# A four-layer graph network on eight cores: rebuilt passage from the statistics pass to the layers, other order tables, 338 filler products

## Chip, cores and metric

The kernel runs on the 8 cores of one Trainium2 chip. Its time is the device time of the slowest core in microseconds (us); a lower one is better. Every core gets all of the input and writes the rows of its own four graphs, so no core waits for another.

## The reference

32 graphs of 512 nodes with 256 features pass through four layers, each in the form x = x + layer(relu(layernorm(x)), adj). Cut to what is computed:

```python
# layer 0: graph convolution, batch norm over all 32 * 512 rows
A = adj + eye; dis = A.sum(-1) ** -0.5
out = (dis[:, :, None] * A * dis[:, None, :]) @ (h @ W.T + b)
flat = out.reshape(B * N, H)
flat = (flat - flat.mean(0)) * rsqrt(flat.var(0) + 1e-5) * bn_weight + bn_bias
out = relu(flat) + res_weight * h
# layer 1: 8-head attention masked by adj
out = softmax(where(adj == 0, -inf, Q @ K.T / sqrt(32))) @ V @ Wo.T + bo
# layer 2: neighbour sum and a gated feed-forward
h = silu(rmsnorm((epsilon * x + adj @ x) @ W1 + b1)); out = h @ W2 + b2
# layer 3: 4-head graph attention, e = leaky_relu(e_i + e_j), masked by adj
out = softmax(e) @ (x @ W)
```

The batch norm's mean and variance run over all 32 graphs. So each core computes layer 0 for every graph, and the three other layers for its own four.

## The kernel before

There are three stretches.

**The statistics pass** (`first_pass` on each engine, calls at L534, L724, L853, L1124, L1582). Per graph, about 9.3 us: the adjacency and the features are split into a high and a low part of reduced precision (`at_high`, `at_low`, `hs_high`, `hs_low`), TensorE (PE) takes 48 products of them (`aggregate`, L1526), ScalarE scales the sums into `y_s` (`take_y`, L839), and PE adds y's gram matrix up over all graphs in two banks (`add_gram`, L1537). The four own graphs also store their result, `pre_bn`, and their residual, `x_res`. The weights of later layers are loaded as they are into `raw` and `raw1` at graph 4.

**The passage** (one piece of straight code on each engine behind `first_pass`). ScalarE takes the high parts of five weights (L861, L863) and VectorE the low parts (`weight_lows`, L1146). VectorE copies the gram sums out (L1130 to L1133), PE multiplies them by the weight (L1593, L1597), VectorE multiplies elementwise (L1150) and PE sums the columns (L1603). Twelve small VectorE steps (L1159 to L1179), each waiting for the one before it, make the variance; GpSimd takes its power (`power`, L662); four more steps and four diagonal products (L1189) follow; one PE product spreads scale and shift over all partitions (L1606), and VectorE copies these rows to `bn_rows` (L1192). GpSimd then sets constants (`late_consts`, L642): filler matrix `sel3`, the ones row of `k_parts`, and others.

**The layers** (`second_pass` on each engine, with the table `ORDER`). Each engine's work for the four graphs is a fixed list of named steps with the graph's number, such as `a.nat3:1`. Steps of `p.` and `a.` are layer 1, `b.` layer 2, `b.`/`h.` layer 3. Engines run their lists in order and meet by semaphores only. A graph starts with `p.x1` (VectorE: scale, shift, relu, residual: L1224, L1227, L1230, then statistics), `p.rstd` (GpSimd), `p.norm` (ScalarE, L787), `p.flip` (PE turns it, L1491). Then come queries, keys and values (L1501). `a.nat0` to `a.nat7` are score products (L1667) of which VectorE takes the key maxima in 16 steps `a.max` (L1288, two to a `nat`; the next `nat` writes the same two bank pairs and waits for both). `a.shift` turns the maxima, and only then can the shifted scores `a.scores` follow (L1692). `b.eye` adds the self loops to the diagonal blocks of `b_at` (L1344); `a.edges` makes the mask of `a_at` (L1241).

SyncE (SP) has a list too. It issues each transfer, and behind an issue that waits all others stand: `a.load` (x and residual of a graph, L547, L550), `a.load0` and `a.load1` (the two halves of the adjacency into the one buffer `a_at`, L557), `b.load` (it again into `b_at`, L567), `p.sortkh`, `p.sortkl`, `p.sortqh`, `p.sortql` (8, 4, 8 and 4 copies that regroup keys and queries by head, L591, L603) and `a.putshift` (L610).

`w.first:n` and `w.last:n` on PE are n filler products of `sel3` whose result nobody reads (`keep_warm`, L1852, L1859). There are 154 and 90.

## Time and profile before

| | us |
|---|---|
| median of 3 runs (lowest, highest) | 910.12 (905.06, 913.45) |
| profiled execution, its own time | 906.19 |
| its span, slowest core (core 2) | 904.3 |
| spans of the eight cores | 897.4 to 904.3 |
| mean granted TensorE clock of core 2 | 0.958 |
| busy: PE, VectorE, ScalarE, GpSimd | 816.8, 626.6, 469.3, 378.4 |
| PE's share of the chain that ended last | 73% |

The span runs from the first to the last instruction. The granted clock is a share of 2.4 GHz: 1.00 is 2.4 and 0.50 is 1.2 GHz. In the timeline a row has its start and its duration in us, the engine, the line, the operation, and in brackets how long the engine stood before it and for whom. A filler product and the work behind it both count as busy PE. The statistics pass ends at about 352 us, the passage at 382.

### The profile page before, as it was taken

How to read it: one execution, taken by the hardware profiler on the slowest of the kernel's cores; microseconds unless marked ns; L12 is line 12 of the kernel's file. 1: busy time of each engine (PE TensorE's matmuls, PEld its weight loads, DVE VectorE, ACT ScalarE, POOL GpSimd, SP SyncE). 2: the span in 40 equal slices, each digit the busy share in tenths (PEclk: the TensorE clock that was granted, in tenths of full speed). 3: DMA queues.
4: the chain of work that ended last, by engine and by line, in shares of the span. 5: the costliest groups of instructions: out<-in, count | busy, mean ns of one | idle time of the engine just before them, and what ended most of it. 6: DMA issues, size and time to landing. Idle time of an engine off the chain costs nothing.

```text
span 904.3 us, 13584 instructions; the slowest of 8 cores (897.4 to 904.3 us)
## 1 busy us (share of the span) xinstructions
PE 816.8 (90%) x4829; PEld 663.8 (73%) x4829; DVE 626.6 (69%) x1275; ACT 469.3 (52%) x842; POOL 378.4 (42%) x438
## 2 busy tenths in 40 slices
PE   1999989999999997777998899899998998999987
PEld 1899989999999997554455546666685765778856
DVE  3778777887889774357776749868787759446445
ACT  3667866787788673111751487246732575243120
POOL 3557645775767560500622471217502283023000
PEclk9999989999999999788999899899998999999999
DMA  8548954555546430055017100800045000200000
GB/s 226 163 164 258 228 190 139 179 165 170 195 147 206 136 125 1 1 168 112 0 24 211 47 1 7 201 3 1 1 120 136 1 1 1 71 1 1 24 1 24
DMA packets 55427, 87.08 MB, mean 96 GB/s; under 512 B 4896, under 2 KB 26272, under 8 KB 55360
## 3 DMA queue, kind: packets, MB, share of 16 engines
q1 hardware_dynamic: 55360, 86.21, 32.7%
q8 instruction: 39, 0.64, 0.3%
q14 instruction: 28, 0.23, 0.1%
HBM read 67.25 MB, written 6.29 MB: 81 GB/s over the span
## 4 chain that ended last, share of the span: by engine, by line
PE 73%; DVE 8%; ACT 6%; issue 5%; POOL 4%; DMA 2%; SPq 1%; POOLq 0%; DVEq 0%; ACTq 0%
PE pair L1526 19%; PE bank L1779 6%; PE obank L1537 6%; PE obank L1706 5%; PE bank L1501 4%; PE pair L1501 4%; PE bank L1846 4%; PE bank L1735 3%; PE bank L1537 3%; PE bank L1859 3%; PE bank L1511 3%; DVE minus_max L1288 2%; PE pair L1692 2%; ACT pT L870 2%; PE pair L1667 2%
## 5 line engine op out<-in xcount | busy, mean ns | idle before, releaser
L757 POOL TENSOR_TENSOR pT<-pT,node_edge 128x1024 f32<-128x1024 f32 x32 | 72.5, 2273 | 117.9 <-ACT pT L870 117.9
L1526 PE MATMUL pair<-wqkv_s,q_parts 128*128 128x258 f32 x768 | 98.5, 289 | 2.2 <-DVE wqkv_s L1072 2.2
L1526 PEld LDWEIGHTS pair<-wqkv_s,q_parts 128*128 128x128 f32 x768 | 95.6, 193 | 2.3 <-issue 2.3
L1526 PE MATMUL pair<-w_room,k_parts 128*128 128x258 f32 x768 | 96.8, 286 | 0.0
L839 ACT ACTIVATE y_s<-pair,diag 128x257 f32<-128x257 f32 x128 | 56.7, 466 | 76.4 <-PE pair L1526 76.2
L1288 DVE TENSOR_REDUCE minus_max<-pair 128x2 f32<-128x1024 f32 x64 | 75.6, 1217 | 28.2 <-PE pair L1667 27.9
L1526 PEld LDWEIGHTS pair<-w_room,k_parts 128*128 128x128 f32 x768 | 93.9, 190 | 0.0
L870 ACT ACTIVATE pT<-pair 128x1024 f32<-128x1024 f32 x64 | 64.0, 1024 | 43.3 <-PE pair L1692 26.0
L1537 PE MATMUL obank<-y_s 128*128 128x258 f32 x256 | 80.7, 397 | 0.0
L1277 DVE TENSOR_TENSOR pT<-pT,node_edge 128x1024 f32<-128x1024 f32 x32 | 52.7, 1655 | 35.0 <-ACT pT L870 35.0
L662 POOL TENSOR_TENSOR diag<-diag,minus_half 128x8 f32<-128x8 f32 x32 | 60.3, 1886 | 37.3 <-DVE diag L1057 30.4
L807 ACT ACTIVATE b_at<-hid,diag 128x256 f32<-128x256 f32 x128 | 66.2, 589 | 8.7 <-POOL diag L716 8.7
L1706 PE MATMUL obank<-pT,v 128*64 128x512 f32 x256 | 63.0, 620 | 3.2 <-ACT rden L926 2.0
L1779 PE MATMUL bank<-w_s,hid 128*128 128x256 f32 x256 | 57.8, 383 | 0.0
L1846 PEld LDWEIGHTS bank<-v,p3T 128*128 128x128 f32 x448 | 52.8, 195 | 5.4 <-issue 2.4
L1537 PEld LDWEIGHTS bank<-y_s 128*128 128x128 f32 x256 | 49.6, 194 | 7.4
L1692 PE MATMUL pair<-q_parts,k_parts 97*128 97x512 f32 x128 | 43.9, 447 | 12.0 <-issue 6.9
L1035 DVE BATCH_NORM_STATS2 diag<-hid 128x6 f32<-128x256 f32 x128 | 44.8, 413 | 14.0 <-DMA hid<-in_x 14.0
L1846 PE MATMUL bank<-v,p3T 128*128 128x65 f32 x448 | 53.2, 277 | 0.9 <-DVE p3T L1447 0.9
L1779 PEld LDWEIGHTS bank<-w_s,hid 128*128 128x128 f32 x256 | 48.0, 190 | 8.3 <-issue 2.3
L674 POOL TENSOR_TENSOR d_ve<-d_mv,minus_one 128x4 f32<-128x4 f32 x4 | 0.8, 202 | 127.1 <-DVE d_mv L1027 127.1
L1859 PE MATMUL bank<-sel 128*128 128x512 f32 x154 | 49.5, 460 | 4.2 <-POOL sel L656 4.2
(234 smaller groups left out, 1768.3 us busy)
## 6 DMA issues: line engine op xcount, KB each, us to landing
pT<-in_adjT SPq DMA_DIRECT2D x44, 512.0 KB, 4.6
hid<-in_x SPq DMA_DIRECT2D x32, 512.0 KB, 5.8
p3T<-in_adjT SPq DMA_DIRECT2D x20, 512.0 KB, 4.7
a_at<-in_adjT SPq DMA_DIRECT2D x8, 512.0 KB, 4.8
k_parts<-high_parts SPq DMA_DIRECT2D x32, 128.0 KB, 2.4
b_at<-in_adjT SPq DMA_DIRECT2D x8, 512.0 KB, 6.6
q_parts<-high_parts SPq DMA_DIRECT2D x32, 128.0 KB, 4.2
x_res<-hid SPq DMA_DIRECT2D x4, 512.0 KB, 5.6
```

The source lines that it names most:

```text
L757: nc.gpsimd.tensor_tensor(half, half, node_edge[:, 0:2, :], ALU.mult).then_inc(a_masked[0].sem, 1)
L807: i = nc.scalar.activation(c_hs[:, t, :], c_x[g % ABUF][:, t, :], ACT.Relu, bias=c_shift[:, g % 2, t:t + 1], scale=c_scale[:, g % 2, t:t + 1])
L870: nc.scalar.activation(dst, pair[p][:, :, :], func, **more).then_inc(a_copied[p].sem, 1)
L1288: nc.vector.tensor_reduce(minus_max[:, t * H1 + 2 * two_heads:t * H1 + 2 * two_heads + 2], pair[p][:, :, :], AX.X, ALU.max, negate=True).t ...
L1501: i = nc.tensor.matmul(dst, a(x, k), b(y, k), start=k == 0 and n == 0, stop=k == K - 1 and n == len(PRODUCTS) - 1)
L1526: i = nc.tensor.matmul(agg_sum[t], c_parts[g % 2][:, a, k, t * P:(t + 1) * P], c_hs_parts[g % 2][:, b, k, :], start=k == 0 and n == 0, sto ...
L1537: i = nc.tensor.matmul(gram[k], y[:, k * P:(k + 1) * P], y[:, k * P:YC], start=g == 0 and t == 0, stop=g == G - 1 and t == T - 1)
L1692: i = nc.tensor.matmul(dst[:, b, :], k_parts[0:ROW_SHIFT + 1, h, k * P:(k + 1) * P], q_parts[0:ROW_SHIFT + 1, h, :], start=True, stop=True)
L1706: last = nc.tensor.matmul(obank[2 * DH1 * i:2 * DH1 * (i + 1), :], two_heads[:, DH1 * i:DH1 * (i + 2)], pT[:, i, k, :], start=k == 0, stop ...
L1779: i = nc.tensor.matmul(dst[:, (t % 2) * D:(t % 2 + 1) * D], hid[:, k, t * P:(t + 1) * P], w2_s[:, k, :], start=k == 0, stop=k == KH - 1)
L1846: i = nc.tensor.matmul(dst[:, t * w:(t + 1) * w], probs[:, k, t * P:(t + 1) * P], v3[:, k * H3 + h, :], start=k == 0, stop=k == T - 1)
L1859: nc.tensor.matmul(into, sel3[:, 0, :], sel3[:, :, :].rearrange("p h n -> p (h n)"), start=True, stop=True)
```

## The change

The weights' splits move into the pass. ScalarE and VectorE take one weight each behind graphs 10 and 12, two at graph 31, and the last behind the last aggregation; for that `wv_s` and half of `w1_s` get places beside the pass's buffers (`wqkv_room`, `w1_room`). Most of the late constants are set at the program's start, in front of the pass; the ones in `v1` and `k_parts` are set behind the pass and ahead of the power.

The chain of the batch norm is rearranged. ScalarE copies the first gram bank. Sums that need only the degrees are made first, the bias terms and the mean are ready before the column sums, and two VectorE steps lie between the column sums and the power. Scale and shift are spread apart: ScalarE makes the scale's two diagonals, PE spreads them, and `p.x1` of graph 0 reads the scale straight from the bank; the shift follows, and ScalarE copies both rows. PE has 1, 6 and 20 warming products of full-precision w0 (`warm`) in this stretch. The 44 fillers ahead of `p.flip:0` are gone.

The five order tables are new throughout. Fillers are 212 of `w.first` and 126 of `w.last`.

```diff
+W_AT = (10, 12, G - 1, G - 1, G)
...
+V_AT = 2 * T * YC
...
-BN_VAR = 11
+BN_VAR = 7
...
-w.first:44 p.flip:0 w.first:8 p.q0:0 p.q1:0 p.k0:0 p.k1:0 p.v0:0 p.v1:0 w.first:3 a.nat0:0 w.first:3 a.nat1:0
...
+p.flip:0 w.first:7 p.q0:0 p.q1:0 p.k0:0 p.k1:0 p.v0:0 p.v1:0 w.first:4 a.nat0:0 a.nat1:0 w.first:6 a.nat2:0 w.first:11
...
+a.edges0:0 p.x1:0 p.flipl:0 p.qlow:0 p.klow:0 a.max00:0 a.max01:0 a.max10:0 a.max11:0 b.eye:0 a.max20:0 a.max21:0
...
+a.load0:0 a.load:0 a.load:1 p.sortkh:0 p.sortkl:0 p.sortqh:0 b.load:0 p.sortql:0 a.load1:0 a.putshift:0 p.sortkh:1
...
-        wqkv_s = sb("wqkv_s", P, 3, 2, K, D, dt=f32r)
-        wq_s, wk_s, wv_s = (wqkv_s[:, i] for i in range(3))
+        wqkv_room = sb("wqkv_room", P, V_AT + 2 * K * D, dt=f32r)
+        wq_s, wk_s, wv_s = (wqkv_room[:, at:at + 2 * K * D].rearrange("p (x k d) -> p x k d", x=2, k=K) for at in (0, 2 * K * D, V_AT))
...
-        w1_s = w1_room[:, 0:2 * K * HID].rearrange("p (x k h) -> p x k h", x=2, k=K)
+        w1_s = w1_room[:, 4 * T * YC - 2 * K * HID:].rearrange("p (k x h) -> p x k h", x=2, k=K)
...
+        scale_rows, shift_rows = obank[:, 0:D], bank[1][:, 0:D]
...
-            def late_consts():
...
+            def early_consts():
+                nc.gpsimd.memset(sel3[:, :, :].bitcast(f32), 0.0).then_inc(early.sem, 1)
+                nc.gpsimd.memset(v3[:, :, DH3:DH3 + 1], 1.0).then_inc(early.sem, 1)
+                nc.gpsimd.memset(u_parts[:, :].bitcast(f32), 0.0).then_inc(early.sem, 1)
+                nc.gpsimd.memset(minus_max[:, :], 0.0).then_inc(early.sem, 1)
                 for n, r in enumerate((0, ROW_LOW)):
                     rows = sel3[r:r + H3, :, :]
-                    pool.wait_ge(late.sem, 6 + n)
+                    pool.wait_ge(early.sem, 4 + n)
                     nc.gpsimd.affine_select(out=rows, in_=rows.bitcast(f32), compare_op=ALU.not_equal, fill=1.0, base=0,
-                                            pattern=[[-1, H3], [0, P]], channel_multiplier=1).then_inc(late.sem, 1)
...
+                                            pattern=[[-1, H3], [0, P]], channel_multiplier=1).then_inc(early.sem, 1)
+                pool.wait_ge(early.sem, 6)
+            def late_consts():
+                pool.wait_ge(w_low.sem, 4)
+                nc.gpsimd.memset(v1[:, :, 1, :], 1.0).then_inc(late.sem, 1)
+                pool.wait_ge(late.sem, 1)
+                pool.wait_ge(*c_agg.upto(G - 1, T))
+                nc.gpsimd.memset(k_parts[ROW_SHIFT:ROW_SHIFT + 1, :, :].bitcast(f32), 1.0).then_inc(late.sem, 1)
...
+            early_consts()
             first_pass(pool, [(2, add_eye), (-1, keep_r), (2, spread), (2, chain)])
+            late_consts()
+            pool.wait_ge(late.sem, 2)
             pool.wait_ge(bn_steps.sem, BN_VAR)
             power(bn_c[:, 3, :], bn_c[:, 2, :], K).then_inc(bn_pow.sem, 1)
-            late_consts()
...
+            weights = [(wv_s[:, 0], raw[2]), (w1_s[:, 0, 1], raw1[1]), (wq_s[:, 0], raw[0]), (wk_s[:, 0], raw[1]),
+                       (w1_s[:, 0, 0], raw1[0])]
+            def weight_high(n):
+                def f(g):
+                    if g == W_AT[n]:
+                        if n == 0:
+                            act.wait_ge(w_raw.sem, (3 + K) * 16)
+                        if n >= 2:
+                            act.wait_ge(*c_agg.upto(G - 2, T))
+                        nc.scalar.activation(weights[n][0], weights[n][1], ACT.Copy).then_inc(w_high.sem, 1)
+                return f
+            first_pass(act, [(1, lambda g: at_high(g, 0)), (1, lambda g: at_high(g, 1)), (0, take_y(0)), (0, weight_high(2)),
...
+                             (0, take_y(3)), (0, for_own(own_take(1))), (0, weight_high(0)), (0, weight_high(1))])
             act.wait_ge(*c_agg.upto(G - 1, T))
...
+            weight_high(4)(W_AT[4])
+            act.wait_ge(*y_used.upto(G - 1, T))
+            nc.scalar.activation(gram_s[:, 0, 0:YC], gram[0], ACT.Copy).then_inc(gram_first.sem, 1)
+            act.wait_ge(bn_steps.sem, BN_VAR + 1)
             for k in range(K):
...
+                i = nc.scalar.activation(diag[:, k, :], ident[:, :], ACT.Copy, scale=bn_c[:, 3, k:k + 1])
+            i.then_inc(bn_diag.sem, 1)
+            act.wait_ge(bn_spread.sem, 2)
+            nc.scalar.activation(bn_shift, shift_rows, ACT.Copy).then_inc(bn_rows_in.sem, 1)
+            def keep_scale(g):
+                act.wait_ge(*a_x1_step.upto(g, 1))
+                nc.scalar.activation(bn_scale, scale_rows, ACT.Copy).then_inc(bn_rows_in.sem, 1)
...
+            def weight_low(n):
+                def f(g):
+                    if g == W_AT[n]:
+                        w, src = weights[n]
+                        dve.wait_ge(w_high.sem, n + 1)
+                        nc.vector.tensor_tensor(w[:, 1], src, w[:, 0].bitcast(f32), ALU.subtract).then_inc(w_low.sem, 1)
+                return f
             first_pass(dve, [(2, c_stats), (1, lambda g: at_low(g, 0)), (2, pair_sums), (2, c_mean_var), (2, column_sums),
                              (1, lambda g: at_low(g, 1)), (2, degrees), (1, hs_low), (1, for_own(residual)),
-                             (-1, for_own(own_o(0))), (1, w0_rest), (-1, for_own(own_o(1)))])
...
+                             (-1, for_own(own_o(0))), (1, w0_rest), (-1, for_own(own_o(1))), (0, weight_low(0)),
+                             (0, weight_low(1)), (0, weight_low(2)), (0, weight_low(3))])
...
+            weight_low(4)(W_AT[4])
+            dve.wait_ge(r_total_ok.sem, 1)
+            nc.vector.tensor_copy(r_tot, r_total).then_inc(bn_steps.sem, 1)
+            nc.vector.tensor_scalar(bias_rows, b0c_s, rows, None, ALU.mult)
+            dve.wait_ge(bn_steps.sem, 1)
+            nc.vector.tensor_scalar(cross, b0c_s, r_tot[:, 0:1], rows, ALU.mult, ALU.mult)
+            nc.vector.tensor_scalar(bias_sq, b0c_s, r_tot[:, 1:2], None, ALU.mult).then_inc(bn_steps.sem, 1)
+            dve.wait_ge(*y_used.upto(G - 1, T))
+            nc.vector.tensor_copy(gram_s[:, 1, P:YC], gram[1]).then_inc(gram_rest.sem, 1)
...
+            dve.wait_ge(wy_ok.sem, 1)
+            dve.wait_ge(bn_steps.sem, 2)
+            nc.vector.scalar_tensor_tensor(out=mean, in0=wy[:, :, 1], scalar=rows, in1=cross, op0=ALU.mult, op1=ALU.add)
+            nc.vector.scalar_tensor_tensor(out=bias_sq, in0=wy[:, :, 0], scalar=2.0, in1=bias_sq, op0=ALU.mult,
+                                           op1=ALU.add).then_inc(bn_steps.sem, 1)
+            dve.wait_ge(bn_steps.sem, 3)
+            nc.vector.tensor_tensor(square_, mean, mean, ALU.mult)
+            nc.vector.tensor_tensor(bias_sq, bias_sq, bias_rows, ALU.mult).then_inc(bn_steps.sem, 1)
+            dve.wait_ge(bn_steps.sem, 4)
+            nc.vector.tensor_tensor(total, bias_sq, square_, ALU.subtract).then_inc(bn_steps.sem, 1)
             dve.wait_ge(weights_in.sem, n_loads * 16)
+            dve.wait_ge(bn_steps.sem, 5)
...
+            nc.vector.scalar_tensor_tensor(out=total, in0=q_sum, scalar=rows, in1=total, op0=ALU.mult, op1=ALU.add).then_inc(bn_steps.sem, 1)
             dve.wait_ge(bn_steps.sem, 6)
...
+            nc.vector.tensor_scalar(var, total, 0.0, BN_EPS, ALU.max, ALU.add).then_inc(bn_steps.sem, 1)
...
+                if g == 0:
+                    dve.wait_ge(bn_spread.sem, 1)
+                if g == 1:
+                    dve.wait_ge(bn_rows_in.sem, 2)
+                scale = scale_rows if g == 0 else bn_scale
+                nc.vector.tensor_tensor(a_o[:, :, :], a_o[:, :, :], scale[:, None, :].broadcast_to(wide),
                                         ALU.mult).then_inc(a_x1_step.sem, 1)
                 dve.wait_ge(*a_x1_step.upto(g, 1))
+                if g == 0:
+                    dve.wait_ge(bn_rows_in.sem, 1)
...
+            def warm(n):
+                for _ in range(n):
+                    nc.tensor.matmul(bank[0][:, 0:D], w0_s[:, 0, 0:P], w0_s[:, 1, :], start=True, stop=True)
...
+            nc.tensor.matmul(r_total, ones[:, :], r_sums, start=True, stop=True).then_inc(r_total_ok.sem, 1)
+            warm(1)
+            pe.wait_ge(gram_first.sem, 1)
             nc.tensor.transpose(gram_corner, gram_s[:, 0, P:D], ident[:, :]).then_inc(gram_turned.sem, 1)
-            pe.wait_ge(gram_in.sem, 2)
+            pe.wait_ge(gram_rest.sem, 1)
+            for k, m in ((0, 1), (1, 1), (0, 0)):
+                nc.tensor.matmul(gram_w_sum[:, m, 0:D], gram_s[:, k, m * P:(m + 1) * P], w0_s[:, k, :], start=k == 0, stop=k == K - 1)
+            pe.wait_ge(gram_last.sem, 1)
+            nc.tensor.matmul(gram_w_sum[:, 0, 0:D], gram_s[:, 1, 0:P], w0_s[:, 1, :], start=False, stop=True).then_inc(gram_w_ok.sem, 1)
             for m in range(K):
                 for k in range(K):
-                    i = nc.tensor.matmul(gram_w_sum[:, m, 0:D], gram_s[:, k, m * P:(m + 1) * P], w0_s[:, k, :], start=k == 0, stop=k == K - 1)
-            i.then_inc(gram_w_ok.sem, 1)
-            for m in range(K):
-                for k in range(K):
-                    nc.tensor.matmul(wy_sum[:, 2 * m:2 * m + 2], w0_s[:, k, m * P:(m + 1) * P], gram_s[:, k, D:YC], start=k == 0, stop=k == K - 1)
-            pe.wait_ge(r_in.sem, 3)
-            nc.tensor.matmul(r_total, ones[:, :], r_sums, start=True, stop=True)
+                    i = nc.tensor.matmul(wy_sum[:, 2 * m:2 * m + 2], w0_s[:, k, m * P:(m + 1) * P], gram_s[:, k, D:YC], start=k == 0, stop=k == K - 1)
+            i.then_inc(wy_ok.sem, 1)
             pe.wait_ge(gram_w_in.sem, 1)
             for m in range(K):
                 for k in range(K):
                     i = nc.tensor.matmul(q_sum[:, m:m + 1], gram_w[:, k, m * P:(m + 1) * P], ones[:, 0:1], start=k == 0, stop=k == K - 1)
             i.then_inc(c_sums.sem, 1)
+            warm(6)
+            pe.wait_ge(bn_diag.sem, 1)
+            nc.tensor.matmul(scale_rows, ones[:, :], diag[:, 0:K, :].rearrange("p t n -> p (t n)"), start=True,
+                             stop=True).then_inc(bn_spread.sem, 1)
             pe.wait_ge(bn_steps.sem, BN_VAR + 4)
-            nc.tensor.matmul(obank[:, :], ones[:, :], diag[:, :, :].rearrange("p t n -> p (t n)"), start=True,
+            nc.tensor.matmul(shift_rows, ones[:, :], diag[:, K:T, :].rearrange("p t n -> p (t n)"), start=True,
                              stop=True).then_inc(bn_spread.sem, 1)
-            pe.wait_ge(bn_steps.sem, BN_VAR + 5)
+            warm(20)
+            pe.wait_ge(bn_rows_in.sem, 1)
             pe.wait_ge(w_low.sem, 3 + K)
+            pe.wait_ge(late.sem, 2)
...
```

Three places show the new order. First PE in the passage; `a_xbo` is the gram copy, `att1T` the elementwise product, `row_buf` the degree sums, `sel` the filler matrix, and the turn of graph 0 is the row with `a_xr`. Before:

```order
L1589 MATMUL bank<-ident,a_xbo 128x128
L1593 MATMUL pair<-w_s,a_xbo 128x256 x4
L1597 MATMUL pair<-a_xbo,w_s 128x2 x4
L1599 MATMUL pair<-row_buf,ones 128x2
L1603 MATMUL bank<-ones,att1T 128x1 x4
L1606 MATMUL obank<-diag,ones 128x512
L1859 MATMUL bank<-sel 128x512 x44
L1491 MATMUL pair<-ident,a_xr 128x128 x8
```

After, with `w_s` alone the warming products:

```order
L1639 MATMUL pair<-row_buf,ones 128x2
L1636 MATMUL bank<-w_s 128x256
L1642 MATMUL bank<-ident,a_xbo 128x128
L1645 MATMUL pair<-w_s,a_xbo 128x256 x3
L1647 MATMUL pair<-w_s,a_xbo 128x256
L1650 MATMUL pair<-a_xbo,w_s 128x2 x4
L1655 MATMUL bank<-ones,att1T 128x1 x4
L1636 MATMUL bank<-w_s 128x256 x6
L1659 MATMUL obank<-diag,ones 128x256
L1662 MATMUL bank<-diag,ones 128x256
L1636 MATMUL bank<-w_s 128x256 x20
L1536 MATMUL pair<-ident,a_xr 128x128 x8
```

The 44 fillers ahead of the turn have become twenty warming products, six more stand ahead of the spread of the scale, and scale and shift have a product each.

Second, SP's list for graph 0 of the layers, from the load of its x (`a_o`, `a_xr`) on. Before:

```order
L557 DMA a_at<-in_adjT 128x2x512
L591 DMA k_parts<-high_parts 32x2x512 x8
L547 DMA a_o<-pre_bn 128x1024
L550 DMA a_xr<-x_res 128x1024
L567 DMA b_at<-in_adjT 128x2x512 x2
L603 DMA k_parts<-pT 32x2x512 x4
L591 DMA q_parts<-high_parts 32x2x512 x8
L557 DMA a_at<-in_adjT 128x2x512
L603 DMA q_parts<-pT 32x2x512 x4
```

After:

```order
L558 DMA a_o<-pre_bn 128x1024
L561 DMA a_xr<-x_res 128x1024
L602 DMA k_parts<-high_parts 32x2x512 x8
L614 DMA k_parts<-pT 32x2x512 x4
L602 DMA q_parts<-high_parts 32x2x512 x8
L578 DMA b_at<-in_adjT 128x2x512 x2
L614 DMA q_parts<-pT 32x2x512 x4
L568 DMA a_at<-in_adjT 128x2x512
```

The second half of `a_at` has moved from ahead of all copies to behind them, and the two halves of `b_at` from behind eight copies to behind twenty.

Third, VectorE in graph 0 from the low part of the turned rows (`hT`) on, with the maxima as `minus_max`. Before:

```order
L1249 TENSOR_TENSOR hT<-pair,hT 128x1024
L1241 TENSOR_SCALAR node_edge<-a_at 128x1024
L1267 TENSOR_TENSOR pT<-pair,high_parts 128x1024 x2
L1288 TENSOR_REDUCE minus_max<-pair 128x2 x10
L1241 TENSOR_SCALAR node_edge<-a_at 128x1024
L1288 TENSOR_REDUCE minus_max<-pair 128x2 x6
```

After:

```order
L1294 TENSOR_TENSOR hT<-pair,hT 128x1024
L1312 TENSOR_TENSOR pT<-pair,high_parts 128x1024 x2
L1333 TENSOR_REDUCE minus_max<-pair 128x2 x4
L1389 SCALAR_TENSOR_TENSOR w_s<-ident,eps_s,b_at 128x128 x4
L1333 TENSOR_REDUCE minus_max<-pair 128x2 x2
L1286 TENSOR_SCALAR node_edge<-a_at 128x1024
L1333 TENSOR_REDUCE minus_max<-pair 128x2 x10
```

The four products into `w_s` from `b_at` are `b.eye` of graph 0. They stand behind four maxima; before, they stood behind all sixteen and the whole of graph 0's masks. The second mask has moved from behind ten maxima to behind six.

## Rows read from the trace of the kernel before

**Rows 1.** Stretches of the passage, TensorE alone: length, busy (records), granted clock, DMA.
```profile
353.00:359.00 6.00, 4.13 (x27) 1.00 0.00 0
361.00:373.00 12.00, 5.27 (x10) 0.50 0.00 1
375.00:382.00 7.00, 7.00 (x32) 1.00 0.01 2
```
**Rows 2.** Timeline of the passage: start, duration, engine, line, operation, idle before it.
```profile
353.46 2.00 PE L1593 MATMUL pair<-w_s,a_xbo 128*128 128x256 f32 x8 [0.38 <-DVE a_xbo L1133]
...
356.57 1.05 PE L1603 MATMUL bank<-ones,att1T 128*128 128x1 f32 x8
...
361.04 0.69 POOL L662 TENSOR_TENSOR bn_c<-bn_c,minus_half 128x2 f32<-128x2 f32 x1 [11.35 <-DVE bn_c L1179]
...
362.35 1.12 DVE L1189 TENSOR_SCALAR diag<-ident,bn_c 128x128 f32<-128x128 f32 x4
...
363.53 2.08 PE L1606 MATMUL obank<-diag,ones 128*128 128x512 f32 x2 [5.91 <-DVE diag L1189]
363.69 3.51 POOL L652 MEMSET k_parts<- 1x4096 f32 x1
...
366.37 1.23 DVE L1224 TENSOR_TENSOR a_o<-a_o,bn_rows 128x1024 f32<-128x1024 f32 x1
367.35 2.31 POOL L656 TENSOR_SCALAR_AFFINE_SELECT sel<-sel 4x512 fp32r<-4x512 f32 x2
...
369.80 12.41 PE L1859 MATMUL bank<-sel 128*128 128x512 f32 x44 [4.20 <-POOL sel L656]
...
374.50 2.08 ACT L787 ACTIVATE a_xr<-a_o,a_sh,a_rs 128x256 f32<-128x256 f32 x4 [21.61 <-POOL a_sh L679]
...
382.06 1.03 PE L1491 MATMUL pair<-ident,a_xr 128*128 128x128 f32 x8
```
**Rows 3.** Stretches of the layers, TensorE alone.
```profile
382.00:458.00 76.00, 62.56 (x251) 0.87 0.34 83
458.00:562.00 104.00, 93.30 (x423) 0.93 0.23 61
562.00:904.00 342.00, 315.15 (x1675) 0.97 0.16 39
```
**Rows 4.** Timeline of the program's start, GpSimd.
```profile
7.34 1.26 POOL L685 TENSOR_TENSOR pT<-pT,ident 128x512 f32<-128x512 f32 x1 [5.38 <-DMA pT<-in_adjT]
```
**Rows 5.** Timeline of the load queue in graph 0 of the layers.
```profile
386.05 0.38 SPq L557 DMA_DIRECT2D a_at<-in_adjT  x1
392.44 5.25 SPq L591 DMA_DIRECT2D k_parts<-high_parts  x8
...
398.85 1.11 SPq L567 DMA_DIRECT2D b_at<-in_adjT  x2
400.01 2.85 SPq L603 DMA_DIRECT2D k_parts<-pT  x4
402.90 6.22 SPq L591 DMA_DIRECT2D q_parts<-high_parts  x8
...
412.74 2.53 SPq L603 DMA_DIRECT2D q_parts<-pT  x4
```
**Rows 6.** Issue to landing, loads into b_at, then loads into a_at.
```profile
DMA to landing us min/median/max: 4.0/6.0/8.2
...
DMA to landing us min/median/max: 3.7/4.4/4.8
```
**Rows 7.** Timeline of VectorE in the layers.
```profile
399.30 2.36 DVE L1288 TENSOR_REDUCE minus_max<-pair 128x2 f32<-128x1024 f32 x2 [0.97 <-PE pair L1667]
...
419.11 2.36 DVE L1288 TENSOR_REDUCE minus_max<-pair 128x2 f32<-128x1024 f32 x2 [0.64 <-PE pair L1667]
...
463.74 1.13 DVE L1344 SCALAR_TENSOR_TENSOR w_s<-ident,eps_s,b_at 128x128 f32<-128x128 f32 x4
...
489.04 0.69 DVE L1241 TENSOR_SCALAR node_edge<-a_at 128x1024 bf16<-128x1024 f32 x1 [2.36 <-DMA a_at<-in_adjT]
```

266 lines of the change are left out of this document (112 added, 154 removed).

## The prediction

> **What bounds the kernel now.** I read the page first, then the chain that ended last, then stretches and timelines. Products on TensorE (PE) make up 73% of the chain. In the statistics pass PE hardly waits, so a handful of conversions more on the other engines there costs little. The passage differs: between 353 and 373 us PE is busy for less than half the time, and its granted clock goes from 1.00 (2.4 GHz) to 0.50 (1.2 GHz) once it has stood [rows 1]. The timeline shows the path [rows 2]: the column sums end at 357.62, GpSimd's power starts at 361.04 and ends at 361.73, the first graph's scaling starts at 366.37, its normalisation ends at 376.58, and only at 382.06 does PE begin that graph's turn, because 44 filler products stand ahead of it. In the layers, 522 us, PE is idle for 51.0 us, and the reduced clock costs up to 27.5 more (0.13 x 76 + 0.07 x 104 + 0.03 x 342) [rows 3]. The first graph of the layers has nothing beside it; every wait there moves the end.
>
> **The passage.** The gram chain up to the column sums keeps its products. Its end moves by some 0.3 us, to 357.3, since the corner and the elementwise product no longer share VectorE with the weight splits. From there to the power the trace has 3.42 us (361.04 - 357.62), two large splits and twelve small steps. Two steps are left, some 0.2 us each with their hand-overs, so about 0.5. The power's 0.7 stays. From its end to the scaling the trace has 4.64 us (366.37 - 361.73). What is left is one small step, 0.2; two diagonal products on ScalarE, which the trace does not show there (VectorE took 1.12 for four, so 0.6 for two; between 0.4 and 1.0); and one PE product of half the old width at full clock. That product is 0.46 at the pace of the four gram products (2.00 for four, with their tail), some 0.65 with hand-over; the old one took 2.08 at the lower clock [rows 2]. PE is the later party: its six warming products, 6 x 0.46 = 2.8, run from 357.3 to 360.1, while the diagonals are ready at 359.4. The scaling then starts at 360.8, 5.6 us sooner. Shift rows and their copy hide behind it (1.23). Scaling to normalisation keeps its 10.2 us, so a_h is ready at 371.0. The twenty warming products cost 20 x 0.46 = 9.2 and end at 370.4, just inside. The late k_parts memset, 3.5 us, now stands before the power, but starts at 350 and ends near 354. So the first turn starts at 371.0 and not at 382.06: **minus 11.0 us**, from -12 to -8 by those bounds.
>
> What is moved into the pass: the constants set early end the program's GpSimd prelude later. After the power the old late set ran from 361.73 to 369.66, 7.9 us, of which 3.5 stay late [rows 2]: at most 4.4 us, and GpSimd stood 5.38 us for its first load [rows 4]. Nothing. Splits inside the pass: 0 to +1.5, taken as 0, since ScalarE and VectorE wait for PE in every turn of it.
>
> **The first graph's key maxima: a new wait.** The load queue works in order, and its order has changed. Before, both halves of a_at and then b_at were called for early [rows 5]. Now b_at stands behind twenty copies and the second half of a_at behind four more, while VectorE's add of the self loops, which needs b_at, has moved up behind the fourth key maximum; before, it came after all sixteen, at 463.74 [rows 7]. Count from the start of the turn, F (382.06 before). K copies are issued from F+10.4 [rows 5]. Eight take 5.3, four 2.9, eight 6.2: b_at is called at F+24.8, its second half at F+25.4. Loads into b_at took 4.0 to 8.2 us to land, median 6.0 [rows 6], so it is there at F+31.4 (29.4 to 33.6). VectorE is through its fourth maximum at F+19.6 (401.66) [rows 7] and stands 11.8 us. Then: 1.1 for the add, 2.4 for two maxima, F+34.9. The second half of a_at, called for at F+28.5 and landing in 4.4, is there by F+33.3; 0.7 for the mask. Ten maxima are left: five pairs of 2.36 with four gaps of 0.64 (full clock) to 0.97 [rows 7], 14.4 to 15.7. The last ends at F+50.0 to F+51.3; before, at 421.47, F+39.4. That is 10.6 to 11.9; with the bounds of landing 8.6 to 14.1. I take the middle at the median landing: **plus 11.3 us**. Nothing hides it, since PE's shift transpose, the scores and all of the layers wait for the last maximum. PE spends the stand on fillers or idle.
>
> The Trainium skill, in "DMA: Bandwidth & Descriptors" (Anatomy of one DMA), puts a transfer at about 2 us fixed plus bytes over 436 GB/s, and says that the semaphore wait stays on the issuing sequencer. By that rule the two halves together would need some 4.4 us, an estimate, and this term would be about 1.6 us smaller; the trace's median of 6.0 us is in a crowded queue, and it decides.
>
> **Graph 1.** The wait of 2.36 us for a_at at 489.04 goes, as the mask is asked for later [rows 7]. But the low K copies and all Q copies of graph 1 now queue behind three loads of a_at, the last released by that later mask: sixteen issues at 0.65 us, 10.4, against some 12 us of maxima and shift. Between -2.4 and +2; I take **-1**.
>
> **Fillers.** In the layers there are 338 in place of 200 (154 + 90 less the 44). 32 records fill 7.00 us at full clock, 0.22 us each; the 12 of the 44 before them took 5.3, 0.44 each [rows 1, 2]. 138 more are 30 us of PE time against 78.5 us of idle and clock loss [rows 3]. Where the tables put them into waits they cost nothing and hold the clock up; where the wait is shorter than the group they push real work back. Bounds: -5 (a sixth of the clock loss back, nothing pushed) to +15 (half of it pushed). I take one tenth, **+3**, as PE's idle share is larger in the stretches that get most of them (13.4 and 10.7 us idle up to 562 us).
>
> **Sum.** -11.0 + 11.3 - 1 + 3 = +2.3 us. The profiled execution took 906.19 us (span 904.3 and 1.9 around it), so 908.5. The median of the runs shown, 910.12, lies 3.9 above the profiled one; on its scale the forecast is 912.4 us. A measurement of this kernel tells about 1% (9.1 us) from no change.
>
> **Rivals.** *The stand does not happen*: b_at is there in time, or the maxima have slack. Then -11.0 - 1 + 0 to 3, about -10: 900. For it: the passage's gain is made of plain rows. Against it: the queue's issues follow one another without overlap [rows 5].
> *Fillers push real products back* (the slower side): one mechanism, PE's in-order queue, in the scores of graphs 0 and 1 and in the stretch after 562, where PE is 92% busy. With half of the 138 on the path it is +15 instead of +3, so 924. It decides from 45 of them on (9.8 us). For it: 109 of them lie behind the second turn. Against it: 0.97 and 0.93 of clock leave something to win back.
> *The passage stays at the lower clock*: the 26 warming products then take 0.88 each, 23 us, and the turn starts no sooner than 381: minus 1 instead of minus 11, 922. Against it: the clock stood at 1.00 through 353 to 359 with 4.13 of 6 us busy [rows 1], and the gaps are now shorter.
>
> **How the numbers follow.** Forecast 0.55, with a range of its own from 904 to 921; no stand 0.18; fillers 0.20; clock 0.07. Half of the no-stand case and little else is faster by over 1% (below 901.0): 0.17. Slower by over 1% (above 919.2): most of the filler and clock cases and an eighth of the forecast's: 0.25. The rest, 0.58, is within 1%. The range 900 to 923 takes in the no-stand case down to its centre and reaches toward the slower two.
>
> **What would show it.** Right: the turn of graph 0 starts near 371; the granted clock stays 1.00 from 353 on; VectorE waits 10 to 14 us for a load into b_at in front of the self-loop add; from turn to shift transpose it is 50 us and not 39.5; PE's busy time in the layers rises by some 25 us or less. Wrong: the self-loop add without a wait (then it is faster), a clock of 0.50 near 362, or a longer layers part with no stand in it (fillers).

## The result and the profile after

The changed kernel is slower: the ratio of its time to that of the kernel before is 1.028, with a 95% interval from 1.019 to 1.038. The two comparable runs took 936.97 and 932.39 us, against a median of 908.93 for the kernel before; that is some 26 us. In its other two runs the four cores of one die had a lower granted clock and took longer; the comparison leaves those out. The forecast was 912.4 us with a range up to 923, so it missed by about 23 us in the difference (+26 and not +2.3).

The profiled execution took 936.97 us, span 934.9 on core 4, the slowest. The page, part 1 and the group of the w.first fillers:

```profile
PE 836.3 (89%) x4979; PEld 685.2 (73%) x4979; DVE 622.2 (67%) x1271; ACT 471.9 (50%) x847; POOL 377.8 (40%) x438
...
L1919 PE MATMUL bank<-sel 128*128 128x512 f32 x212 | 63.9, 432 | 0.0
```

Stretches of the changed kernel, TensorE (PE) alone, columns as in [rows 1, 3]; the first row answers to [rows 1], the last three to [rows 3]:

```profile
353.00:359.00 6.00, 6.00 (x37) 1.00 0.00 1
...
369.00:462.00 93.00, 66.73 (x277) 0.85 0.26 63
462.00:568.00 106.00, 98.05 (x466) 1.00 0.23 55
568.00:935.00 367.00, 328.82 (x1742) 0.96 0.16 39
```

In the passage the clock stays at 1.00 and PE is busy. The part behind it took 566 us on this core, and 522 before. Where these went is read best from the starts of a few PE products that stand in both kernels. The table is worked out from the timelines of all eight cores, each entry the median over the cores. The first column is the start of the turn of graph 0 (p.flip:0), each other the time from the landmark to its left. "shift" is the shift transpose of a graph, "turn" its p.flip, "flip3" b.flip30 (the input of its layer 3), "spread" b.spread, each with the graph's number.

```
                   turn0 shift0 turn1 shift1 turn2 flip3:0 shift2 turn3 flip3:1 shift3 spread2 flip3:2 spread3 flip3:3  end  all from turn0
before             377.7  39.6  36.6  49.7   36.5   37.5   18.8   47.6   41.2   21.3   35.3    43.1    38.1    36.1   40.4   522.3
changed            365.9  50.3  38.9  48.2   40.8   41.6   17.6   44.6   54.6   21.1   35.9    49.4    38.8    36.3   40.3   558.3
e1_store_early     367.2  50.9  38.8  48.3   41.7   41.6   17.6   44.6   44.0   18.2   35.9    50.5    38.8    36.4   40.4   547.4
e2_b_at_early      369.0  40.2  39.1  48.3   41.1   41.6   17.6   44.6   54.6   19.2   35.9    49.4    38.8    36.3   40.4   547.7
e3_both_moves      367.9  38.8  39.0  48.2   40.7   41.6   17.6   44.6   44.0   18.9   35.9    49.5    38.8    36.3   40.4   535.1
e4_passage_alone   366.0  39.9  36.6  49.8   36.5   37.4   18.8   47.6   41.1   21.3   35.2    43.1    38.1    37.4   40.3   524.1
e10_no_fillers     366.5  41.2  40.5  50.8   41.1   37.8   18.3   47.6   41.6   21.1   35.3    43.1    40.6    43.8   57.5   560.8
```

The first turn is 11.8 us earlier, the layers 36.0 us longer, the span 24.0 us longer (medians 925.3 and 901.3). Two stretches hold 24 of the 36: the first, up to the shift of graph 0 (+10.7), and from the turn of graph 3 to the input of graph 1's layer 3 (+13.4). A third holds 6.3 (b.spread:2 to graph 2's layer 3), a fourth 4.3 (the shift of graph 1 to the turn of graph 2), a fifth 4.1 (from there to graph 0's layer 3); the one before the turn of graph 3 gives 3.0 back.

Timeline of the passage of the changed kernel, in answer to [rows 2]:

```profile
355.35 1.05 PE L1655 MATMUL bank<-ones,att1T 128*128 128x1 f32 x8
...
357.04 0.70 POOL L676 TENSOR_TENSOR bn_c<-bn_c,minus_half 128x2 f32<-128x2 f32 x1 [4.59 <-DVE bn_c L1221]
...
357.97 0.69 ACT L894 ACTIVATE diag<-ident,bn_c 128x128 f32<-128x128 f32 x2 [6.59 <-DVE bn_c L1223]
...
358.93 0.59 PE L1659 MATMUL obank<-diag,ones 128*128 128x256 f32 x2
...
359.64 1.22 DVE L1267 TENSOR_TENSOR a_o<-a_o,obank 128x1024 f32<-128x1024 f32 x1 [0.19 <-PE obank L1659]
...
367.07 2.07 ACT L803 ACTIVATE a_xr<-a_o,a_sh,a_rs 128x256 f32<-128x256 f32 x4 [6.69 <-POOL a_sh L693]
...
369.28 1.06 PE L1536 MATMUL pair<-ident,a_xr 128*128 128x128 f32 x8 [0.69 <-ACT a_xr L803]
```

The power starts 0.64 us behind the column sums, the scaling 1.9 us behind the power's end (4.64 before), and the turn comes right behind the normalisation, where 44 fillers stood before.

Timelines of graph 0, VectorE and then SyncE's queue, in answer to [rows 7, 5]:

```profile
386.23 2.36 DVE L1333 TENSOR_REDUCE minus_max<-pair 128x2 f32<-128x1024 f32 x2 [0.68 <-PE pair L1725]
401.95 1.14 DVE L1389 SCALAR_TENSOR_TENSOR w_s<-ident,eps_s,b_at 128x128 f32<-128x128 f32 x4 [13.37 <-DMA b_at<-in_adjT]
...
405.49 0.69 DVE L1286 TENSOR_SCALAR node_edge<-a_at 128x1024 bf16<-128x1024 f32 x1
...
420.20 2.36 DVE L1333 TENSOR_REDUCE minus_max<-pair 128x2 f32<-128x1024 f32 x2 [1.02 <-PE pair L1725]
```

```profile
379.67 5.25 SPq L602 DMA_DIRECT2D k_parts<-high_parts  x8
...
387.54 5.09 SPq L602 DMA_DIRECT2D q_parts<-high_parts  x8
392.67 1.14 SPq L578 DMA_DIRECT2D b_at<-in_adjT  x2
...
397.17 0.74 SPq L568 DMA_DIRECT2D a_at<-in_adjT  x1
```

VectorE stands 13.37 us ahead of the self-loop add (L1389), on a load that was called for at 392.67. On the other seven cores it stands 9.6 to 11.9 us.

Timelines of the changed kernel behind the turn of graph 3, VectorE and then SyncE's queue:

```profile
681.55 0.86 DVE L1508 SCALAR_TENSOR_TENSOR x<-bank,rden,x 128x64 f32<-128x64 f32 x4
682.32 0.68 DVE L1286 TENSOR_SCALAR node_edge<-a_at 128x1024 bf16<-128x1024 f32 x1
...
703.55 0.69 DVE L1427 TENSOR_TENSOR x<-bank,x_mid 128x512 f32<-128x512 f32 x1 [15.31 <-issue]
```

```profile
673.20 5.12 SPq L602 DMA_DIRECT2D k_parts<-high_parts  x8
683.03 0.37 SPq L568 DMA_DIRECT2D a_at<-in_adjT  x1
683.45 1.78 SPq L578 DMA_DIRECT2D b_at<-in_adjT  x2
685.27 3.37 SPq L614 DMA_DIRECT2D k_parts<-pT  x4
688.75 5.35 SPq L602 DMA_DIRECT2D q_parts<-high_parts  x8
694.14 0.60 SPq L588 DMA_DIRECT2D out<-x  x1
```

This stand of 15.31 us was in no term of the forecast. L1427 is b.x30:1, layer 2's residual sum of graph 1, and it writes `x_out`. It waits until graph 0's result has left that buffer (h.store:0, the transfer `out<-x`). VectorE finished that result at 682.4, with h.head3:0 (the rows at 681.55). In the old table h.store:0 stands right behind p.sortkh:3. In SyncE's new table it stands behind a.load1:3, b.load:2, p.sortkl:3 and p.sortqh:3. The first of these waits for VectorE's own mask a.edges0:3 (L1286 at 682.32, ending at 683.0; the load is issued at 683.03). Then come two loads into b_at and twelve copies, and the store goes out at 694.14, 11.7 us later than it could, and lands 9.4 us after that. On this core the profile finds no releaser for the idle time and calls it "issue": the wait must be looked for in the code of the line. On the other cores the same line stands 11.1 to 13.5 us, and on three of them (1, 3 and 6) the profile names the store `out<-x`.

### The profile page after: what moved, and what is told of

Its sections match the earlier page's. It is cut to its first block, busy times and chain, and to the rows that moved or that the text cites. A ratio compares the mean times of both kernels' runs of the same rounds, so it can differ in the third digit from the quotient of the medians.

```text
span 934.9 us, 13889 instructions; the slowest of 8 cores (920.7 to 934.9 us)
## 1 busy us (share of the span) xinstructions
PE 836.3 (89%) x4979; PEld 685.2 (73%) x4979; DVE 622.2 (67%) x1271; ACT 471.9 (50%) x847; POOL 377.8 (40%) x438
## 4 chain that ended last, share of the span: by engine, by line
PE 70%; DVE 8%; issue 6%; SPq 4%; POOL 4%; DMA 4%; ACT 3%; POOLq 0%; DVEq 0%; ACTq 0%
PE pair L1571 16%; PE obank L1766 6%; PE obank L1582 5%; PE bank L1839 5%; PE bank L1906 4%; PE bank L1919 4%; PE bank L1546 4%; PE pair L1752 3%; PE pair L1546 3%; PE bank L1795 3%; PE bank L1582 3%; PE bank L1556 2%; DVE minus_max L1333 2%; SPq L602 2%; PE bank L1611 2%
## 5 line engine op out<-in xcount | busy, mean ns | idle before, releaser
L1571 PE MATMUL pair<-wqkv_room,q_parts 128*128 128x258 f32 x768 | 98.6, 289 | 2.2 <-DVE wqkv_room L1111 2.2
L1571 PEld LDWEIGHTS pair<-wqkv_room,q_parts 128*128 128x128 f32 x768 | 95.7, 194 | 2.3 <-issue 2.3
L1322 DVE TENSOR_TENSOR pT<-pT,node_edge 128x1024 f32<-128x1024 f32 x32 | 47.3, 1491 | 39.6 <-ACT pT L909 39.6
L1919 PE MATMUL bank<-sel 128*128 128x512 f32 x212 | 63.9, 432 | 0.0
L1839 PE MATMUL bank<-w_s,hid 128*128 128x256 f32 x256 | 57.5, 382 | 0.1
L803 ACT ACTIVATE p3T<-x,d_sh,d_rs 128x256 f32<-128x256 f32 x16 | 8.3, 589 | 92.2 <-POOL d_sh L693 92.2
L1582 PEld LDWEIGHTS bank<-y_s 128*128 128x128 f32 x256 | 49.3, 193 | 7.5
L1919 PEld LDWEIGHTS bank<-sel 128*128 128x128 f32 x212 | 41.6, 205 | 17.4 <-issue 9.3
```

The lines of the kernel that those rows point to most:

```text
L1571: i = nc.tensor.matmul(agg_sum[t], c_parts[g % 2][:, a, k, t * P:(t + 1) * P], c_hs_parts[g % 2][:, b, k, :], start=k == 0 and n == 0, sto ...
L1582: i = nc.tensor.matmul(gram[k], y[:, k * P:(k + 1) * P], y[:, k * P:YC], start=g == 0 and t == 0, stop=g == G - 1 and t == T - 1)
L1839: i = nc.tensor.matmul(dst[:, (t % 2) * D:(t % 2 + 1) * D], hid[:, k, t * P:(t + 1) * P], w2_s[:, k, :], start=k == 0, stop=k == KH - 1)
L1919: nc.tensor.matmul(into, sel3[:, 0, :], sel3[:, :, :].rearrange("p h n -> p (h n)"), start=True, stop=True)
```

## The experiments

In the tables below a move of an entry is shown as its neighbourhood before and after. "Both moves" means e3. Ratios are to the kernel before, with a 95% interval; the changed kernel has 1.028.

**e1_store_early.** SyncE's table, store ahead of the load:

```diff
-p.sortkh:3 a.load1:3 b.load:2 p.sortkl:3 p.sortqh:3 h.store:0 p.sortql:3
+p.sortkh:3 h.store:0 a.load1:3 b.load:2 p.sortkl:3 p.sortqh:3 p.sortql:3
```

> The changed kernel with one entry of the SyncE table moved: h.store:0 stands behind p.sortkh:3, ahead of a.load1:3, and no longer behind p.sortqh:3. Theory S (output store): in the changed kernel VectorE stood 15.3 us (core 4; 11.1 and 11.4 on cores 0 and 5) ahead of the residual add of graph 1's layer 2 (L1427), because x may not be overwritten until graph 0's result is stored, and the store is queued behind a load of a_at that VectorE releases itself late. The wait should fall to under 4 us, and the time by 10 to 14 us: ratio to the kernel before about 1.015 instead of 1.028, and the stretch from the turn of graph 3 to the transpose of graph 1's layer 3 input 40 to 46 us instead of 54 to 57. Theory F (fillers and the order on TensorE): the stand only covers work that TensorE does anyway, and the time falls by less than 3 us, ratio 1.025 or more.

Measured: 1.0105 (1.0031 to 1.0178), 921.72 us. From turn 3 to flip3:1 it is 44.0 us instead of 54.6. SyncE and VectorE there (slowest core):

```profile
681.37 0.39 SPq L586 DMA_DIRECT2D out<-x  x1
```

```profile
681.26 0.69 DVE L1284 TENSOR_SCALAR node_edge<-a_at 128x1024 bf16<-128x1024 f32 x1
...
688.23 0.68 DVE L1425 TENSOR_TENSOR x<-bank,x_mid 128x512 f32<-128x512 f32 x1
```

The residual sum (688.23) starts without a wait. Theory S holds: 10.9 us of layers come from the place of one entry in a table.

**e2_b_at_early.** SyncE's table:

```diff
-a.load:1 p.sortkh:0 p.sortkl:0 p.sortqh:0 b.load:0 p.sortql:0 a.load1:0 a.putshift:0
+a.load:1 a.load1:0 b.load:0 p.sortkh:0 p.sortkl:0 p.sortqh:0 p.sortql:0 a.putshift:0
```

> The changed kernel with a.load1:0 and b.load:0 moved in the SyncE table to directly behind a.load:1, ahead of the copies of keys and queries. Theory as predicted (stand for b_at, priced at 11.3 us): VectorE's wait ahead of the self-loop add of graph 0 (13.4 us on core 4, 10.6 on cores 0 and 5) goes to 0 to 1 us; the turn of graph 0 to its shift transpose takes 40 to 43 us instead of 53.5; the time falls by 9 to 13 us: ratio 1.014 to 1.018. Rival (given back): the time falls by less than 4 us, as graph 1's transfers and the stand for the output store in graph 1's layer 2 take over. Since the later stand depends on when VectorE releases a_at, it should stay as long as it is (11 to 15 us) and the gain should arrive whole.

Measured: 1.0111 (1.0016 to 1.0207). Turn 0 to shift 0 is 40.2 us instead of 50.3, the layers are 10.6 us shorter, and the later stand stays (54.6). The predicted stand is there with the predicted size.

**e3_both_moves.**

> Both moves in the SyncE table together. Theory S plus the stand for b_at as two independent terms: minus 20 to minus 27 us against the changed kernel, so the time is that of the kernel before within 0.8 per cent (ratio 0.995 to 1.008). Theory F: the sum of both is under 14 us, ratio 1.013 or more.

Measured: 0.9971 (0.9938 to 1.0004), 911.0 us. The layers shorten by 23.2 us, against 10.9 and 10.6 for the single moves: the two stands are independent and together they hold 23.2 of the 36.0 us that the layers grew by; with them gone the passage's gain covers the rest.

**e4_passage_alone.** The changed program with the old tables:

```diff
 "tensor"
-w.first:44 p.flip:0 w.first:8
+p.flip:0 w.first:8
 "scalar"
-p.norm:0 p.flipc:0
+p.norm:0 p.rows:0 p.flipc:0
```

> The new passage and the splits inside the pass, with the five order tables of the kernel before (without the 44 fillers ahead of p.flip:0, and with the step that keeps the scale rows behind p.norm:0). The prediction's passage term is minus 11.0 us (minus 12 to minus 8): the turn of graph 0 starts at 369 to 372 us instead of 382, the rest of the layers keeps its 522 us, ratio 0.987 to 0.991. Rival (the gain is given back in graph 0, because loads, copies or the mask come later relative to the turn): turn at 370, but turn to shift transpose grows from 39.5 to over 43 us and the ratio is 0.994 or more.

Measured: 0.9865 (0.9807 to 0.9923), 899.4 us. First turn at 366.0, layers 524.1 us: the passage's 11.7 us arrive but for 1.8. Its interval lies below 1, so it beats both kernels, by some 1.3% over the kernel before, and no other version here is measurably faster.

**e5_tables_alone.** The kernel before with the new tables (w.first:44 ahead of p.flip:0 kept).

> The kernel before (its old passage, its splits, its 44 fillers ahead of p.flip:0) with the five order tables of the changed kernel. If the passage is worth 12.3 us wherever it stands, as it was with the old tables, the ratio is about 1.028 + 0.013 = 1.041, so 37 us slower than before. Rival: part of the tables' loss is made by the new passage (loads of graph 0 come later relative to a turn that is early): then the old passage hides some of the stand for b_at, and the ratio is 1.025 to 1.033.

Measured: 1.0398 (1.0355 to 1.0441); layers 561.3 us. The passage is worth 0.0117 of the ratio with the new tables and 0.0135 with the old: passage and tables add up.

**e17_self_loops_late.** VectorE's table of the changed kernel, the waiting step moved and not the load:

```diff
-a.max11:0 b.eye:0 a.max20:0 a.max21:0 a.edges1:0 a.max30:0
+a.max11:0 a.max20:0 a.max21:0 a.edges1:0 a.max30:0
...
-a.max70:0 p.x1:1
+a.max70:0 b.eye:0 p.x1:1
```

> The changed kernel with b.eye:0 moved in VectorE's table behind a.max70:0, so that the self-loop add is no longer in front of the key maxima; SyncE's table as changed. If the stand were b_at's alone, the time falls by 10 to 13 us (ratio 1.015 to 1.018), as when the loads were moved. Theory of the covered wait: the mask of the second half (a.edges1:0, behind the sixth maximum) needs the second half of a_at, which is called for 3.7 us after b_at and lands in 4.4 us; VectorE then stands about 8 to 11 us there in place of the 10.6 for b_at, and the ratio is 1.025 to 1.029.

Measured: 1.0271 (1.0217 to 1.0326); turn 0 to shift 0 51.5 us. VectorE, core 5:

```profile
399.19 0.69 DVE L1284 TENSOR_SCALAR node_edge<-a_at 128x1024 bf16<-128x1024 f32 x1 [10.93 <-DMA a_at<-in_adjT]
...
416.71 1.13 DVE L1387 SCALAR_TENSOR_TENSOR w_s<-ident,eps_s,b_at 128x128 f32<-128x128 f32 x4
```

The self-loop add now waits for nothing (416.71), but the mask L1284 waits 10.93 us for a_at. Two loads were late, and the first wait covered the second. A stand is only gone if everything behind it in both queues is there.

**e10_no_fillers.** The program of e4 with all 200 w.first and w.last entries taken out of TensorE's table.

> The new passage with the old tables, and all 200 filler products of the layers left out (w.first and w.last). Scaling 138 of 338 away in the changed tables left the layers as long as they were, so theory N (fillers here win back as much clock as they cost): ratio 0.983 to 0.991, the mean granted clock falls by 0.01 to 0.03. Rival C (the clock they hold is needed): the clock falls below 0.93 and the ratio is 0.995 or more. Rival P (pure cost): ratio under 0.982.

Measured: 1.0308 (1.0287 to 1.0329), 938.42 us against e4's 899.4. Stretches of e10 and then of e4, TensorE, core 5; the second row of each runs from flip3:3 to the end:

```profile
369.00:445.00 76.00, 42.45 (x154) 0.66 0.35 83
...
876.00:934.00 58.00, 41.89 (x164) 0.56 0.03 9
```

```profile
369.00:445.00 76.00, 61.95 (x255) 0.89 0.34 83
...
847.00:888.00 41.00, 31.41 (x197) 0.98 0.04 14
```

Without fillers the granted clock of the first stretch is 0.66 and not 0.89, that of the last 0.56 and not 0.98, and the layers grow by 36.7 us: 17.2 of them behind flip3:3 (57.5 instead of 40.3) and 8.9 in the two stretches ahead of it. So the 200 fillers cost nothing on balance; they are worth 4% of this kernel. The Trainium skill, in "TensorE: Matmul & The Clock Gate" (Part 1), says that the array's default state is the throttled one and that activity releases it; these rows agree.

**e7_fewer_fillers.** Both moves, 338 fillers scaled to 200, group by group.

> Both moves in the SyncE table, and the 338 filler products scaled to 200, group by group (212 and 126 become 110 and 90), all else in place. As predicted (a tenth of the 138 on the path, +3 us): the time falls by 1 to 5 us, ratio 0.992 to 0.996. Rival (half of them push real work): it falls by 10 us or more, ratio 0.986 or less. Second rival (they hold the clock up): it rises, ratio over 0.999, and the mean granted clock falls below 0.97.

Measured: 1.0044 (1.0017 to 1.0071), slower than e6 on the same chip (0.9974, 0.9945 to 1.0002) and than e3. The mean clocks of its cores are 0.953 to 0.967, where e3's are 0.973 to 0.984. The 138 extra fillers gain some 4 to 7 us in these tables (3.6 in the median of the layers, 0.7% of the ratio); on balance they don't cost 3. Both sides can be seen: with fewer fillers the two stretches between the shift of graph 1 and flip3:0 are 2.6 us shorter than in e3 (39.9 and 39.8, not 40.7 and 41.6), but the two behind spread3 are 5.5 us longer (37.6 and 44.6, not 36.3 and 40.4).

**e13_more_fillers and e16_early_more.** The old tables with fillers scaled to 338, or with the groups of graphs 0 and 1 doubled.

> The new passage with the old tables, their 200 fillers scaled group by group to 338 (110 and 90 become 212 and 126), nothing else. The step of the prediction (138 more cost 3 us, between -5 and +15) would give 0.9865 + 0.003 = 0.990. Theory N (what they cost they win back in clock): 0.984 to 0.991, mean granted clock up from 0.965 to 0.975 or more. Rival P (beyond 200 they only push): 0.994 or more.

> The new passage with the old tables, and only the w.first groups ahead of p.flip:2 (graphs 0 and 1) doubled: 109 more fillers, where the granted clock is 0.83 to 0.95 and TensorE waits most. Theory N: the clock there goes to 0.95 or more, the stretch from the first turn to the turn of graph 2 (161.7 us) shortens by 0 to 3 us, ratio 0.983 to 0.987. Rival P: it grows by 5 us or more, ratio 0.992 or more.

Measured: 0.9897 (0.9849 to 0.9944) and 0.9883 (0.9842 to 0.9924), beside e4's 0.9865 on another chip: no difference can be told. Layers are 525.8 and 526.5 us, against 524.1. In the old tables the gain of fillers is used up at 200. There too they do both: from the turn to the shift of graph 0 it takes 42.1 and 42.7 us and not 39.9, and from the turn to the shift of graph 1 47.7 and 48.1 and not 49.8.

**e12_no_warming.** The program of e4 without two lines:

```diff
-            warm(6)
...
-            warm(20)
```

> The new passage with the old tables, and without the 6 and the 20 warming products. With them gone TensorE stands from about 357 us to the scale product and from there 8 us to the first turn. Theory of the prediction (they hold the clock): the granted clock reads 0.50 around 365 to 375, the turn is no earlier than 368, and the first graph's queries, keys and values at half clock cost 3 to 7 us: ratio 0.990 to 0.994. Rival: the scale product, no longer behind six warming ones, comes 0.5 to 1 us sooner and the clock recovers at once: ratio 0.984 to 0.988.

Measured: 0.9899 (0.9875 to 0.9923), median span 894.7 against 891.3. The granted clock from 352 to 369, core 5:

```profile
352.00:369.00 17.00, 5.78 (x30) 0.59 0.00 0
```

It is 0.59 and not 1.00, and turn 0 to shift 0 takes 41.6 us and not 39.9. The direction is as expected, the size (3 us) at its lower end, and the intervals of the two kernels overlap.

**e11_keep_44.** The tables of e4 with w.first:44 ahead of p.flip:0.

> The new passage with the old tables, and the 44 fillers ahead of p.flip:0 kept. The twenty warming products end near 368.8 us at full clock, so 44 more at 0.22 us take 9.7 us and the first turn starts at 378 us instead of 369: ratio 0.9865 + 0.0100 = 0.996 to 0.998; the shorter chain alone is then worth only 3 to 4 us, and dropping the fillers the rest. Rival: they start earlier and overlap the scaling, and cost under 4 us, ratio 0.991 or less.

Measured: 909.27 and 905.69 us, two runs and no ratio. In the profile the first turn stands at 377.0 (median), 11.0 later than e4's and 0.7 earlier than before (377.7). TensorE ahead of it, core 5:

```profile
356.79 8.80 PE L1632 MATMUL bank<-w_s 128*128 128x256 f32 x40
365.24 10.38 PE L1915 MATMUL bank<-sel 128*128 128x512 f32 x44
```

The twenty warming products and the 44 fillers stand one behind the other, 19.2 us in all, and only the two together hide the gain. The 44 without the twenty were not tried; by these rows they would end near 367 on this core (an estimate). So e11 shows that the 44 must go when the warming products come, and not how much the shorter chain is worth without them.

**The rest of the new tables' loss: e6, e8, e9, e15, e18.** With both moves the layers still take 535.1 us, 12.8 more than before. Each of these changes e3's tables at one place: h.head3:1 and b.edges:2 ahead of a.div1:3 (e6), a.load:2 ahead of a.load0:1 (e8), w.last:10 and w.last:6 behind b.spread:2 out (e9), 26 of 27 fillers between p.flip:2 and b.flip30:0 out (e15), and e9 with a.scores71:3 and a.scores70:3 ahead of h.values20:1 (e18).

> Both moves in the SyncE table, and in VectorE's table h.head3:1 and b.edges:2 ahead of a.div1:3, as in the kernel before (a.div1:3 waits 5.7 to 6.9 us for a broadcast of reciprocals in graph 3's attention, and the store of graph 1, which b.x30:2 waits for, is behind it). Theory S again (the second, smaller stand for an output store, 7.0 us on core 4): the stretch from b.spread2 to the transpose of graph 2's layer 3 falls from 49.5 to 43 to 45 us and the time by 4.5 to 7 us, ratio 0.990 to 0.992. Rival: a.div1:3 itself is late then and its product Wo waits, under 2 us gained: ratio 0.995 or more.

> Both moves in the SyncE table, and a.load:2 ahead of a.load0:1, so that the residual of graph 2 is not queued behind the three loads of a_at and sixteen copies of graph 1. VectorE's wait of 4.2 us for it ahead of p.x1:2 should go. If it is on the path, the stretch from the shift transpose to the turn of graph 2 (40.7 us) and the time fall by 2 to 4 us, ratio 0.993 to 0.995. Rival: TensorE is busy with the scores of graph 1 and fillers there and turns graph 2 no sooner, within 1 us, ratio 0.996 to 0.998.

> Both moves in the SyncE table, and the two filler groups w.last:10 and w.last:6 that stand between b.spread:2 and b.out20:2 taken out (322 fillers left). Theory G (the fillers' own guard): w.last writes the second pair of banks and so waits until ScalarE has read all of graph 3's scores; TensorE stood 3.83 us for that, and the sixteen then ran at 0.35 us each, 5.7 us, with the products h.values30:1 and b.out2 of graph 2 behind them. The stretch from b.spread:2 to the transpose of graph 2's layer 3 (49.5 us) falls by 5 to 9 us and the ratio by 0.006 to 0.009, to about 0.990. Rival: a.values30:3 waits for the same softmax anyway and b.out2 for VectorE, and less than 2 us is gained, ratio 0.995 or more.

> Both moves in the SyncE table, and of the 27 fillers between p.flip:2 and b.flip30:0 in TensorE's table (27 against 1 there in the old one) all but one taken out. With both moves the stretch from the turn of graph 2 to the transpose of graph 0's layer 3 is 41.6 us against 37.4 with the old tables, at a granted clock of 1.00 against 0.94. Theory push: 26 x 0.22 = 5.7 us leave the queue, the clock gives 1 to 2 back, the stretch is 37 to 39 us and the time falls by 3 to 4.5 us, ratio 0.992 to 0.994. Rival: the next wait takes the time over (VectorE or ScalarE bound), under 1.5 us, ratio 0.996 or more.

> Both moves in the SyncE table, w.last:10 and w.last:6 out, and a.scores71:3 and a.scores70:3 ahead of h.values20:1 in TensorE's table (they stood behind h.values20:1 and h.values21:1, 3.7 us of products). The stretch from b.spread:2 to the transpose of graph 2's layer 3 is 43.1 us in the kernel before, 49.5 with both moves, 47.0 without the sixteen fillers. Theory (the last softmax of graph 3 is late by the order of the scores): it falls to 43.5 to 45 us and the ratio is 0.991 to 0.994. Rival (VectorE's a.div1:3 ahead of h.head3:1 and b.edges:2, or the store of graph 1 behind them, sets it): it stays at 46 to 48 us, ratio 0.995 or more.

Measured: 0.9974 (0.9945 to 1.0002), 1.0017 (0.9994 to 1.0039), 1.0031 (0.9979 to 1.0083), 1.0004 (0.9980 to 1.0029) and 0.9994 (0.9966 to 1.0022). None is told from e3. The stretch from b.spread:2 to flip3:2 (43.1 before, 49.5 in e3) is 49.9 in e6, 47.0 in e9 and 50.6 in e18. TensorE in e6 (core 5), with the guarded fillers L1917:

```profile
748.24 0.47 PE L1893 MATMUL bank<-u_parts,sel 128*128 128x512 f32 x1 [0.28 <-DVE x L1506]
752.54 4.04 PE L1917 MATMUL pair<-sel 128*128 128x512 f32 x10 [3.83 <-ACT pT L907]
756.51 1.94 PE L1764 MATMUL obank<-pT,v 128*64 128x512 f32 x8
...
762.17 1.68 PE L1917 MATMUL pair<-sel 128*128 128x512 f32 x6
```

The fillers wait 3.83 us for ScalarE's reads of the bank that they write, and run for 5.7 us. In e9 they are gone, and the same place reads so on core 0 and then on core 5:

```profile
748.12 3.38 PE L1764 MATMUL obank<-pT,v 128*64 128x512 f32 x8 [2.79 <-ACT rden L963]
...
753.36 1.94 PE L1764 MATMUL obank<-pT,v 128*64 128x512 f32 x8
```

```profile
756.40 2.68 PE L1764 MATMUL obank<-pT,v 128*64 128x512 f32 x8 [2.79 <-ACT rden L963]
...
762.61 3.68 PE L1764 MATMUL obank<-pT,v 128*64 128x512 f32 x8
```

The granted clock (fourth number) on core 0, on core 5, and on core 3:

```profile
748.00:750.00 2.00, 1.88 (x6) 0.50 0.00 0
752.00:754.00 2.00, 2.00 (x17) 1.00 0.00 0
```

```profile
758.00:760.00 2.00, 2.00 (x9) 0.50 0.02 4
764.00:766.00 2.00, 2.00 (x6) 0.50 0.00 0
```

```profile
757.00:774.00 17.00, 17.00 (x57) 0.51 0.00 1
```

The stand of 2.79 us is the same on all eight cores, and on all eight the clock falls to 0.50 at it. What differs is how long it stays there: some 3 us on cores 0, 6 and 7, whose stretches are 44.4 to 44.6 us, 7 on core 1 (46.2), 10 on cores 4 and 5 (47.8), 14 on core 2 (48.7), and 17 on core 3 (51.2), although TensorE is busy throughout. In e3, with the fillers in place, it is 3 to 7 us and the stretch is 49.3 to 50.7 on every core. So the sixteen fillers cost some 5 us where the clock comes back soon, and give them back on the cores where it would not; the slowest of eight cores is one of those. VectorE in e6 and in e18, core 5:

```profile
775.74 0.69 DVE L1425 TENSOR_TENSOR x<-bank,x_mid 128x512 f32<-128x512 f32 x1 [5.52 <-DMA out<-x]
779.59 0.69 DVE L1425 TENSOR_TENSOR x<-bank,x_mid 128x512 f32<-128x512 f32 x1 [3.16 <-PE bank L1837]
```

```profile
772.83 0.86 DVE L1506 SCALAR_TENSOR_TENSOR x<-bank,rden,x 128x64 f32<-128x64 f32 x4
...
783.36 1.29 DVE L1425 TENSOR_TENSOR x<-bank,x_mid 128x512 f32<-128x512 f32 x2 [8.54 <-DMA out<-x]
```

In e6 the second result store holds it up for 5.52 us, with PE's products late besides (3.16 more). In e18 the scores come sooner, and VectorE waits 8.54 us for the same store. From these rows it looks as if, whichever is mended, another sets the time: e6, e9 and e18 mend one or two of three. That is argued and not shown, as all three together were not tried. In e15 the stretch itself shortened by 2.0 us and the next, to the shift of graph 2, took 1.2 back. In e8 the stretch to the turn of graph 2 is 0.8 us shorter, but the one ahead of it, to the shift of graph 1, 4.8 us longer; VectorE's wait for the residual is gone there (4.20 us on core 5 in e3), but a_at, whose loads now stand behind the moved one, is 3.71 us late for the mask (0.65 in e3).

## Why the prediction was wrong

**Passage, minus 11.0: right.** Measured minus 11.8 us at the first turn (medians), and minus 12.3 in the ratio of e4 (minus 10.0 in the medians of the spans). The single steps were near: column sums to power 0.64 (0.5), power's end to scaling 1.9 (2.3 by the prediction's instants), clock 1.00 throughout. The rival of a lower clock did not happen. Its price of ten us was that of the 26 warming products at half pace, and no run shows it: e12 lets the clock fall by leaving them out, and the lower clock behind them costs 3 us.

**Constants and splits moved into the pass, 0: right.** The column sums start at 352.0 us in the changed kernel and at 352.1 in the one before (medians of the cores).

**Stand for b_at, plus 11.3: right in place, mechanism and size.** Plus 10.7 us; VectorE waits 9.6 to 13.4 us (11.8 predicted). The rival without a stand falls. One thing was not seen: the statement that a_at's second half is there by then was true only because the stand for b_at came first (e17). On core 4 b_at was released 9.3 us after its call, and the prediction's instants have 6.6 us for that. The Trainium skill's rule from "DMA: Bandwidth & Descriptors" (Anatomy of one DMA) was fitted to transfers that GpSimd issues, while SyncE issues these; its estimate of 4.4 us is farther off, and to let the trace decide was the better choice.

**Graph 1, minus 1: right from its turn to its shift (48.2 and not 49.7; VectorE waits under 1 us for a_at, and not 2.36), and wrong around it.** The stretch ahead of its turn is 2.3 us longer. The one from its shift to the turn of graph 2 is 4.3 us longer. VectorE waits 4.2 to 4.7 us there on the cores read (0, 4 and 5) for the residual of graph 2, whose load stands behind the sixteen copies; that this wait is on the path was argued and, in e8, not borne out as a gain.

**Fillers, plus 3: wrong sign.** The prediction asked how many are on the path, with a price of 0.22 us each, and gave the clock a few microseconds. That price is there (2.6 us in e7, 2.0 in e15), but the runs show the other side to be the large one: 200 fillers are worth 37 us of layers (e10), 138 more gain some 4 to 7 us in the new tables (e7) and nothing that can be told in the old (e13, e16). PE's busy time in the layers rose by 22.6 us, as forecast; that says nothing of whether it was on the path. The filler rival, which put the slower outcome down to them, falls as well; the time came out above its 924 for another reason.

**The term that was missing, plus 13.4.** This is the step that failed: the sum's reach. After graph 1 it had no term but the fillers', although the tables were new throughout. SyncE's queue was gone through for graphs 0 and 1 and not for graph 3, where a store that VectorE waits for is queued behind a load that VectorE itself releases. Moving that one entry takes back 10.6 of the 13.4 us (e1). The same question had been asked two paragraphs earlier, of b_at. Together with 6.3 us at the second store, 6.6 more around the turns of graphs 1 and 2, and 4.1 ahead of graph 0's layer 3, this makes the 36 us: 10.7 predicted and found, 13.4 + 6.3 + 4.3 + 2.3 + 4.1 not predicted, and some 5 us back in entries of the other sign.

What stays open: the split of the last 12.8 us. Their places are known from the table of stretches; their causes only in part (the sixteen fillers of e9, which cost some 5 us on three cores and less on the others; the 26 of e15, 2.0 us in one stretch), and no single repair of five brought a gain in time.

## What to carry to other kernels

When a hand-written order changes on a queue that works in order, go through every issue of it, and ask for each whether something that an engine waits for now stands behind something which the same engine releases; stores that free a buffer count as much as loads. A stand that is removed shows the next one: before moving the waiting step, look for what else was called for late. Fillers are to be judged by the clock of the stretch and not by their count: here the first 200 were worth 4%, and further ones little or nothing. And a stand is to be looked at on all cores: the same one cost three cores almost no clock and another 17 us at half of it.

## What was not expected of the hardware

- How much the granted clock hangs on fillers: 0.66 against 0.89 in the first 76 us of the layers (core 5), and 0.56 against 0.98 behind flip3:3, with the same real products (e10, e4).
- A stand of 2.79 us ahead of the same products took the clock of all eight cores to 0.50, but for 3 us on some and up to 17 on others (e9). On core 3 TensorE was busy for all of 757 to 774 and its clock stayed at 0.51: once it has fallen, work alone did not bring it back at once. The two cores with the longest low clock (2 and 3) have the longest spans of that run, 906.7 and 907.7 us.
- The first turn differs by 7 us between cores that do the same work (375.1 to 382.1 in the kernel before). The difference is there already at the column sums (349.8 to 356.6), so it arises in the statistics pass; what makes it is open.
